# Causal attention: softmax sums and weighted values on four column groups, the raw product carried out by ScalarE and multiplied later by GpSimd

## What was changed

The sums: each matmul against the ones has 32 output columns instead of 64. The sums of the two heads over query columns 0 to 255 go to partition groups 0 to 31 and 32 to 63, those over columns 256 to 511 to groups 64 to 95 and 96 to 127, so bank 7 holds 128x256 sums where it held 128x512. That is six matmuls of at most 256 columns where it was four of 128 and 384.

The product with the values: each head's 64 value columns are split in two parts of 32, written to partition group 2·part+head. That is 16 matmuls of 32 output columns for eight of 64, with the same moving data and the same widths (512, 384, 256, 128).

After it: ln, exp and the first step of the inverse work on 128x256; the second step is two operations of 64x256; DMA moves each half of the inverse to the other 64 partitions (two transfers per unit of 64 partitions x 1 KB); ScalarE copies the negated product from bank 6 to attn_t (128x512) at the start of the next slot; GpSimd multiplies attn_t by the inverse (128x512). VectorE's multiplication is gone. The rows of Wo and of the values' bias are permuted to suit.

```diff
             def sums(v):
                 pe.wait_ge(added, 4 * v + 4)
                 if has(v + 2):
                     pe.wait_ge(v_out, v + 3)
                 elif v:
+                    pe.wait_ge(neg_out, v)
+                for h in (0, 1):
+                    mm(su[QUARTER[h], 0:T], ones64[:, 0:Q], p_of(v, 0, h, 0, T), start=True, stop=True)
+                for h in (0, 1):
+                    mm(su[QUARTER[2 + h], :], ones64[:, 0:Q], p_sum[:, v % 2, h, T:3 * T], start=True, stop=True)
+                for h in (0, 1):
+                    last = mm(su[QUARTER[h], T:2 * T], ones64[:, 0:Q], p_sum[:, v % 2, h, 0:T], start=True, stop=True)
+                last.then_inc(sum_done, 1)
+
+            def weigh(v):
+                pe.wait_ge(masked, 3 * v + 3)
+                if not has(v + 2):
                     pe.wait_ge(o_out, v)
-                for h in (0, 1):
-                    mm(su[HALF[h], 0:T], ones64[:, :], p_of(v, 0, h, 0, T), start=True, stop=True)
-                for h in (0, 1):
-                    last = mm(su[HALF[h], T:S], ones64[:, :], p_sum[:, v % 2, h, :], start=True, stop=True)
-                last.then_inc(sum_done, 1)
-
-            def weigh(v):
-                pe.wait_ge(masked, 3 * v + 3)
                 for j in range(NT):
-                    for h in (0, 1):
-                        last = mm(o_ps[HALF[h], j * T:S], v_nat[:, v // 2 % 2, j, v % 2, HALF[h]], p_of(v, j, h, 0, S - j * T),
-                                  start=(j == 0), stop=(j == NT - 1))
+                    for part in (0, 1):
+                        for h in (0, 1):
+                            last = mm(o_ps[QUARTER[2 * part + h], j * T:S],
+                                      v_nat[:, v // 2 % 2, j, v % 2, h * D + part * Q:h * D + (part + 1) * Q],
+                                      p_of(v, j, h, 0, S - j * T), start=(j == 0), stop=(j == NT - 1))
                 last.then_inc(o_done, 1)
...
                 if part == 0:
                     if v >= 3:
                         pe.wait_ge(o_out, v - 2)
+                        pe.wait_ge(neg_out, v - 2)
...
+            def carry(v):
+                b, p = place(v)
+                act.wait_ge(o_done, v + 1)
+                nc.scalar.activation(attn_t[:, p, b * S:(b + 1) * S], o_ps, ACT.Copy, scale=-1.0).then_inc(o_out, 1)
+
             def slot(u):
+                if has(u - 2):
+                    carry(u - 2)
                 if has(u):
                     exponentials(u, 0)
                     exponentials(u, 1)
...
                     inverse(u - 1)
-                    normalise(u - 1)
...
                 dve.wait_ge(err_out, v + 1)
-                if v:
-                    dve.wait_ge(o_out, v)
-                V.scalar_tensor_tensor(out=r_neg[:, :], in0=su, scalar=2.0, in1=r_near[:, :],
-                                       op0=ALU.subtract, op1=ALU.mult).then_inc(neg_out, 1)
-
-            def normalise(v):
-                b, p = place(v)
-                dve.wait_ge(neg_out, v + 1)
-                dve.wait_ge(o_done, v + 1)
-                V.scalar_tensor_tensor(out=attn_t[:, p, b * S:(b + 1) * S], in0=o_ps, scalar=-1.0,
-                                       in1=r_neg[:, :], op0=ALU.mult, op1=ALU.mult).then_inc(o_out, 1)
+                if v >= 2:
+                    dve.wait_ge(product_out, v - 1)
+                for n in (0, 1):
+                    last = V.scalar_tensor_tensor(
+                        out=r_neg[HALF[n], v % 2, n * S // 2:(n + 1) * S // 2], in0=su[HALF[n], :], scalar=2.0,
+                        in1=r_near[HALF[n], :], op0=ALU.subtract, op1=ALU.mult)
+                last.then_inc(neg_out, 1)
...
                 if has(u):
-                    for part in range(3):
-                        sum_keys(u, part)
+                    sum_keys(u, 0)
+                if has(u - 2):
+                    product(u - 2)
+                if has(u):
+                    sum_keys(u, 1)
+                    sum_keys(u, 2)
+
+            def product(v):
+                b, p = place(v)
+                attn = attn_t[:, p, b * S:(b + 1) * S]
+                pool.wait_ge(o_out, v + 1)
+                pool.wait_ge(neg_out, v + 1)
+                pool.wait_ge(crossed[v % 2], 32 * (v // 2 + 1))
+                nc.gpsimd.tensor_tensor(attn, attn, r_neg[:, v % 2, :], ALU.mult).then_inc(product_out, 1)
...
+            def cross(v):
+                sp.wait_ge(neg_out, v + 1)
+                for n in (0, 1):
+                    cols = slice(n * S // 2, (n + 1) * S // 2)
+                    sp.dma_start(r_neg[HALF[1 - n], v % 2, cols], r_neg[HALF[n], v % 2, cols]).then_inc(crossed[v % 2], 16)
+
             sp.wait_ge(filled, 1)
             for v in range(UNITS):
                 rows(v)
+                if has(v - 2):
+                    cross(v - 2)
```

More of the change, by code:

```diff
@@ L13 @@
 HALF = [slice(0, D), slice(D, 2 * D)]
+Q = D // 2
+QUARTER = [slice(Q * g, Q * (g + 1)) for g in range(4)]
 C = 77
@@ L59, in self_attention @@
         p_sum = sb("p_sum", [128, 2, 2, S - T])
-        ln_sum = sb("ln_sum", [128, S])
-        r_near = sb("r_near", [128, S])
-        r_neg = sb("r_neg", [128, S])
+        ln_sum = sb("ln_sum", [128, S // 2])
+        r_near = sb("r_near", [128, S // 2])
+        r_neg = sb("r_neg", [128, 2, S])
         ones64 = sb("ones64", [128, D])
@@ L71, in self_attention @@
         o_ps = banks[:, 6, :]
-        su = banks[:, 7, :]
+        su = banks[:, 7, 0:S // 2]
         x_in = [sem(f"x_in{b}") for b in range(B)]
@@ L87, in self_attention @@
             sem(n) for n in "x_nat_in bias_done keys_done keys_hi_out keys_out bias_out x_out y_done prep".split())
-        masked, added = sem("masked"), sem("added")
+        masked, added, product_out = sem("masked"), sem("added"), sem("product_out")
+        crossed = [sem(f"crossed{n}") for n in (0, 1)]
         CONSTS = 16 * 2
@@ L166, in sums @@
                 elif v:
-                    pe.wait_ge(o_out, v)
+                    pe.wait_ge(neg_out, v)
                 for h in (0, 1):
-                    mm(su[HALF[h], 0:T], ones64[:, :], p_of(v, 0, h, 0, T), start=True, stop=True)
+                    mm(su[QUARTER[h], 0:T], ones64[:, 0:Q], p_of(v, 0, h, 0, T), start=True, stop=True)
                 for h in (0, 1):
-                    last = mm(su[HALF[h], T:S], ones64[:, :], p_sum[:, v % 2, h, :], start=True, stop=True)
+                    mm(su[QUARTER[2 + h], :], ones64[:, 0:Q], p_sum[:, v % 2, h, T:3 * T], start=True, stop=True)
+                for h in (0, 1):
+                    last = mm(su[QUARTER[h], T:2 * T], ones64[:, 0:Q], p_sum[:, v % 2, h, 0:T], start=True, stop=True)
                 last.then_inc(sum_done, 1)
@@ L175, in weigh @@
                 pe.wait_ge(masked, 3 * v + 3)
+                if not has(v + 2):
+                    pe.wait_ge(o_out, v)
                 for j in range(NT):
-                    for h in (0, 1):
-                        last = mm(o_ps[HALF[h], j * T:S], v_nat[:, v // 2 % 2, j, v % 2, HALF[h]], p_of(v, j, h, 0, S - j * T),
-                                  start=(j == 0), stop=(j == NT - 1))
+                    for part in (0, 1):
[3 more added lines that the diff above has]
+                                      p_of(v, j, h, 0, S - j * T), start=(j == 0), stop=(j == NT - 1))
                 last.then_inc(o_done, 1)
@@ L339, in _ @@
                     split_x(u // PAIRS + 1)
-            steps["scalar"] = exponentials, reciprocal
+            steps["scalar"] = exponentials, reciprocal, carry
         @block.vector
@@ L441, in _ @@
                     split_x(u // PAIRS + 1)
-            steps["vector"] = inverse, normalise
+            steps["vector"] = (inverse,)
         @block.gpsimd
@@ L508, in _ @@
                 slot(u)
-            steps["gpsimd"] = sum_keys, add_bias
+            steps["gpsimd"] = sum_keys, add_bias, product
         @block.sync
@@ L537, in _ @@
                     sp.dma_start(kept["x_s"][:, :, :, :], x_nat).then_inc(x_nat_in, 16)
-    signals = dict(o_out=o_out, exp_out=exp_out, max_out=max_out, bias_out=bias_out, keys_hi_out=keys_hi_out,
+            cross(LAST - 1)
+            cross(LAST)
+    signals = dict(o_out=o_out, neg_out=neg_out, product_out=product_out, exp_out=exp_out, max_out=max_out, bias_out=bias_out, keys_hi_out=keys_hi_out,
                    keys_out=keys_out, x_out=x_out, prep=prep)
@@ L580, in rest_of_layer @@
             kept[n] for n in "x_s kx_hi kx_lo fkq sc_r sc_20 sc_p neg_sel halves".split())
-        o_out, exp_out, max_out, bias_out, keys_hi_out, keys_out, x_out, prep = (
-            signals[n] for n in "o_out exp_out max_out bias_out keys_hi_out keys_out x_out prep".split())
+        o_out, neg_out, product_out, exp_out, max_out, bias_out, keys_hi_out, keys_out, x_out, prep = (
+            signals[n] for n in "o_out neg_out product_out exp_out max_out bias_out keys_hi_out keys_out x_out prep".split())
```

(28 more changed lines are left out.)

## The computation

```python
q = jnp.einsum('bse,hed->bhsd', x, Wq) + bq[None, :, None, :]
k = jnp.einsum('bse,hed->bhsd', x, Wk) + bk[None, :, None, :]
v = jnp.einsum('bse,hed->bhsd', x, Wv) + bv[None, :, None, :]
scores = jnp.einsum('bhsd,bhtd->bhst', q, k) / jnp.sqrt(jnp.float32(DH))
causal = jnp.tril(jnp.ones((seq_len, seq_len), dtype=bool))
scores = jnp.where(causal[None, None, :, :], scores, -jnp.inf)
attn = jax.nn.softmax(scores, axis=-1)
out = jnp.einsum('bhst,bhtd->bhsd', attn, v)
out = out.transpose(0, 2, 1, 3).reshape(x.shape[0], seq_len, NUM_HEADS * DH)
return out @ Wo + bo
```

## The kernel as it stood

| | |
|---|---|
| time, three runs | 421.54, 421.7, 421.75 us |
| time of the profiled execution | 420.25 us |
| its span | 418.5 us |
| PE busy | 383.1 us (92%) |
| DVE busy | 307.4 us (73%) |
| ACT busy | 237.4 us (57%) |
| POOL busy | 239.7 us (57%) |
| share of the chain that ended last: PE | 77% |
| share of the chain that ended last: DVE, ACT | 11%, 6% |

### Its profile

How to read it: one execution, slowest core, us unless ns; L and a number is a source line. 1 busy time by engine, 2 the same in 40 slices (tenths; PEclk the granted TensorE clock), 3 DMA queues, 4 the chain that set the end, 5 groups by cost and what they waited for, 6 DMA issues and landing times.

```text
span 418.5 us, 9900 instructions
## 1 busy us (share of the span) xinstructions
PE 383.1 (92%) x3698; PEld 276.6 (66%) x3698; DVE 307.4 (73%) x924; ACT 237.4 (57%) x352; POOL 239.7 (57%) x338
## 2 busy tenths in 40 slices
PE   3789999999999999999999999799999999998821
PEld 1587677776777767777677777667876865544410
DVE  0667888778887788887887788784536636789896
ACT  2356655566566665576655665464321356787941
POOL 3368785566655666666656667375825422132775
PEclk9989999999999999999999999899999999999985
DMA  7112011010103100000000000000000000000001
GB/s 254 22 8 53 3 17 27 4 8 5 5 4 80 26 1 3 2 4 3 1 2 2 2 3 2 0 2 3 3 0 2 2 2 0 2 2 2 25 27 52
DMA packets 41568, 6.96 MB, mean 17 GB/s; under 512 B 38320, under 2 KB 40240, under 8 KB 41392
## 3 DMA queue, kind: packets, MB, share of 16 engines
q1 hardware_dynamic: 41520, 6.32, 9.4%
HBM read 5.12 MB, written 1.05 MB: 15 GB/s over the span
## 4 chain that ended last, share of the span: by engine, by line
PE 77%; DVE 11%; ACT 6%; issue 3%; DMA 1%; SPq 0%; POOLq 0%; POOL 0%; DVEq 0%; ACTq 0%
PE banks L178 14%; PE banks L152 14%; PE banks L220 10%; PE banks L704 7%; PE banks L197 5%; PE banks L136 4%; PE banks L158 4%; PE banks L171 4%; PE banks L748 3%; PE banks L761 3%; PE banks L169 2%; PE banks L727 2%; ACT probs L292 1%; DVE unused L358 1%; PE banks L684 1%
## 5 line engine op out<-in xcount | busy, mean ns | idle before, releaser
L292 ACT ACTIVATE probs<-banks 128x768 f32<-128x768 f32 (+1 forms) x96 | 84.9, 885 | 106.4 <-PE banks L158 106.4
L358 DVE CUSTOM_DVE_ANT_0 unused<-banks,neg_mask 128x512 bf16<-128x512 f32 (+3 forms) x256 | 112.6, 487 | 27.6 <-PE banks L136 26.2
L457 POOL TENSOR_SCALAR_AFFINE_SELECT probs<-probs 128x256 f32<-128x256 f32 x128 | 51.1, 412 | 104.7 <-ACT probs L292 101.4
L178 PE MATMUL banks<-probs,v_nat 128*64 128x256 f32 (+3 forms) x512 | 74.5, 433 | 0.0
L178 PEld LDWEIGHTS banks<-probs,v_nat 128*64 128x64 f32 x512 | 36.6, 137 | 45.3 <-issue 40.4
L903 POOL TENSOR_TENSOR rstd<-var_e,halves 128x4 f32<-128x4 f32 (+1 forms) x16 | 14.4, 898 | 60.1 <-DVE var_e L979 59.8
L152 PE MATMUL banks<-q_hi,k_hi 64*128 64x256 f32 (+3 forms) x256 | 44.1, 336 | 1.6 <-ACT probs L292 1.6
L367 DVE SCALAR_TENSOR_TENSOR q_lo<-banks,bias_qk,q_hi 128x512 fp32r<-128x512 f32 x32 | 24.0, 751 | 28.4 <-ACT q_hi L311 28.4
L158 PE MATMUL banks<-shift,ones_r 64*128 64x256 f32 (+3 forms) x256 | 41.9, 320 | 1.5 <-DMA shift<-neg_max 1.5
L152 PE MATMUL banks<-q_lo,k_hi 64*128 64x256 f32 (+3 forms) x256 | 42.2, 322 | 0.0
L152 PE MATMUL banks<-q_hi,k_lo 64*128 64x256 f32 (+3 forms) x256 | 42.1, 321 | 0.0
(11 more groups left out here) (125 smaller groups left out, 833.9 us busy)
## 6 DMA issues: line engine op xcount, KB each, us to landing
shift<-neg_max SPq DMA_DIRECT2D x256, 0.5 KB, 2.0
attn_t<-w_qkv SPq DMA_DIRECT2D x1, 1344.0 KB, 7.2
attn_t<-xT SPq DMA_DIRECT2D x4, 256.0 KB, 7.4
x_s<-x_nat SPq DMA_DIRECT2D x1, 1024.0 KB, 5.0
wo_s<-wo SPq DMA_DIRECT2D x1, 512.0 KB, 4.2
out<-y_out SPq DMA_DIRECT2D x2, 256.0 KB, 2.8
out<-y_out SPq DMA_DIRECT2D x4, 128.0 KB, 1.7
neg_mask<-causal SPq DMA_DIRECT2D x1, 256.0 KB, 4.0
```

The lines of the kernel that those rows point to most:

```text
L178: last = mm(o_ps[HALF[h], j * T:S], v_nat[:, v // 2 % 2, j, v % 2, HALF[h]], p_of(v, j, h, 0, S - j * T), start=(j == 0), stop=(j == NT - 1))
L292: nc.scalar.activation(probs[:, v % 2, AT[j]:AT[j] + 2 * n].rearrange("p (h s) -> p h s", h=2), st[:, :, 0:n], ACT.Exp, scale=D ** -0.5).t ...
L358: last = V.tensor_tensor_reduce(out=unused[:, h, at:at + n], in0=mx[:, h, at:at + n], in1=neg_mask[:, S - n:S], scale=-1.0, scalar=3.0e38, ...
L457: return nc.gpsimd.affine_select(out=blk, in_=blk, compare_op=ALU.is_ge, fill=0.0, base=0, pattern=pattern + [[1, T]], channel_multiplier=-1)
```

## Timing with the edit

Run time went down by 3.3%.

The changed kernel takes 408.07 us (median of 4 runs, 407.55 to 408.58), the kernel before 421.73 us on the same chip (421.54 to 422.74): ratio 0.9672, 95% interval 0.9651 to 0.9693, 13.7 us less. The profiled execution spans 406.4 us; before it was 418.5 us.

A forecast was written before the change was run, and what follows sets the result against it. The prediction took TensorE to bound the self-attention: from 421.7 us, minus 4 us for its sums and product and 1 us for fewer waits on VectorE, it expected near 417 us, within 409 to 425 us.

The forecast's parts named there:

- these two terms: Self-attention: TensorE's sums and product save about 4 us in 32 units; fewer waits of TensorE for VectorE save about 1 us.
- TensorE as the only bound: Self-attention slots: only a change in TensorE's own time, or a new wait of it, counts.
- the moved work's worth: Work moved off VectorE to ScalarE and GpSimd may shorten TensorE's few waits for VectorE by about 1 us.
- Four groups side by side: Product with the values: four 32-column groups run together, so 32 instructions stay near 2.15 to 2.3 us by width alone.
- The floor: Sums and product: 0.055 us per narrow instruction; sums save 0.36 us, product loses 0.23, net 0.13 us per unit.
- a smaller floor at 32 columns: Sums and product: if both go by width, 0.4 us per unit is saved and the time is about 409 us.
- ScalarE and GpSimd: Moved work mostly fits holes: ScalarE's copy about 0.65 us in 1.95 us idle, GpSimd's product 1.29 us in 1.25 us idle.

## Afterwards

### Why the direction was right and the gain nearly three times too small

The prediction was 417 us, 4.7 us less, within 409 to 425 us; measured were 408.07 us, 13.7 us less.

**The main cause.** In each regular slot TensorE needs 0.46 us less for the softmax sums: the 12 instructions of 32 output columns on four column groups take 0.46 us from their start to the product's, where 8 of 64 output columns on two groups took 0.92 us. TensorE bounds the slots, and a slot fell from 8.61 to 8.14 us. To have all of this, two other parts of the change were needed: the split product, and the work taken off VectorE. With only TensorE's part changed, both the sums and the product, the kernel took 413.02 us (ratio 0.9803, 0.9781 to 0.9824) with slots of 8.35 us; the whole change has 0.9672 (0.9651 to 0.9693) and 8.14 us. So narrow sums and product bring about 8.3 us, and the moved work another 1.3% or 5.5 us. In the profiled executions, from the first product to the last, the two are 6.7 and 5.2 us; the rest of the 8.3 us lies mostly ahead of the first product and was not explained. The prediction had these two terms at 4 and 1 us, and each is short by more than 4 us.

**TensorE as the only bound: right for the kernel before, incomplete for the one after.** The prediction counted TensorE's own time and valued VectorE's relief at 1 us of waits. But VectorE stood right behind. In the kernel before it ended its multiplication (L405) 0.06 us before it started the next maxima (L358), and those start 0.49 us after their matmul (L136):

```profile
210.29 0.69 DVE L405 SCALAR_TENSOR_TENSOR attn_t<-banks,r_neg 128x512 f32<-128x512 f32 x1
210.55 0.44 PE L136 MATMUL banks<-k_hi,q_hi 64*128 64x512 f32 x2
211.04 0.69 DVE L358 CUSTOM_DVE_ANT_0 unused<-banks,neg_mask 128x512 bf16<-128x512 f32 x1
```

In the changed kernel VectorE has been idle for 0.67 us when the maxima's matmul comes, and starts them as long after it, 0.49 us. So in the kernel before it was in time, with 0.06 us to spare. When TensorE's slot shrinks by more than that, VectorE comes late: with only the sums narrowed it started the maxima 0.62 us after their matmul, and with sums and product narrowed and nothing moved 0.78 us. In this last kernel TensorE's weight loads wait for VectorE twice in a slot, 0.21 us for its reading of bank 6 and 0.22 us for its maxima, and the slot is 8.35 us where the whole change has 8.14 us. This step, the moved work's worth, was sized at 1 us and measured at 5.5 us. No run moved one piece of the work alone, so how the 5.5 us divide among the shorter operations on the sums, the multiplication that is gone and ScalarE's earlier reading of bank 6 stays open. "PSUM Bottleneck" in the Trainium skill's page "TensorEngine Tiling (Array Packing)" says that after a fourfold speedup of TensorE by tiling the copy out of PSUM may become the bottleneck, and advises using both ScalarE and VectorE for it. The trace agrees as to the direction, though only the sums became twice as fast here: the slot is 0.21 us shorter with ScalarE reading bank 6, and GpSimd and DMA had their share in the relief.

**Moving the work is worth nothing by itself.** With all of it moved and the product split, but the wide sums put back, the kernel took 423.21 us with slots of 8.74 us; with only the product split, and nothing moved, 423.71 us and 8.76 us. The two savings are not additive: relief of VectorE brings nothing while TensorE needs the longer slot, and once TensorE is faster VectorE holds it.

**Four groups side by side: right.** The prediction took from the cross-attention's 16 instructions in 1.85 us that four groups of 32 columns run together. The product's 32 instructions take 2.16 us in the chain, where 16 took 2.15 us.

**The floor: wrong, and the larger part of the miss on TensorE.** The prediction charged every narrow instruction at least 0.055 us, read from pairs of 128 moving columns that start 0.11 us apart. It made 0.66 us of the sums and 2.38 us of the product, 0.13 us saved per unit; measured are 0.46 and 2.26 us from start to start, after 0.92 and 2.25 us, so 0.45 us saved in all. Those pairs have stationaries of 128 columns. With 32 of the 128 stationary columns and the same moving ones, they started 0.06 us apart, and that kernel took 404.06 us. And the sums cut into 32 instructions of 64 columns took 0.47 us, 0.015 us each. The prediction named this case, a smaller floor at 32 columns with 0.4 us saved per unit, and gave 409 us for it, but did not take it as the likeliest. That 409 us lies so near is partly luck: it comes from TensorE's saving alone, without the 1 us for the moved work, and TensorE's part alone measured 413.02 us. The lower end of the range was this same figure, so the range had no room for both terms.

**What it did not see: the two TensorE parts need each other.** The product split alone made the kernel slower, 423.71 us (ratio 1.0049, 1.0028 to 1.0070). With the sums narrow and the product wide, the product's weight loads began 0.22 us after the last sums' start, together with its first matmul; with both narrow they began 0.1 us before that start and the matmul 0.11 us after. So a change of width between the two costs 0.11 us. "Key Properties" on the same page of the Trainium skill says that changing the tiling mode, and not just the tile, drains TensorE; the trace agrees, with 0.10 to 0.11 us at this border. The run with only the sums narrowed took 416.21 us with slots of 8.35 us, 0.21 us more than the changed kernel's. The border is 0.11 us of that, the wide product behind it 0.04 us, and 0.06 us lies in the rest of the slot. The kernel with both parts narrow and nothing moved has slots of 8.35 us too, but from another cause: there the sums and the product take no longer than in the changed kernel, and the waits for VectorE make up all of it.

**ScalarE and GpSimd: right.** ScalarE's copy takes 0.60 us and ends before the next exponentials' scores are ready (0.43 us idle behind it). GpSimd's product takes 1.29 us, after a wait of 0.77 us for the DMA, and delays nothing that TensorE waits for in a regular slot. The prediction's reading that both fit into holes held.

### What to carry to other kernels

Before taking time off the bounding engine, look in its slot for the engine that goes from one operation to the next with no idle bracket where it takes over the other's result: it is the next bound, whatever its busy share (73% here), and moving its work brings something only once the first engine is faster. Read the cost of a narrow matmul from one with the same stationary width, since a spacing seen with 128 stationary columns may be that of the load. Narrow neighbouring stages of TensorE together, so that the loads of one still run under the matmuls of the other.

### What the runs showed of the hardware

- On four column groups, 32 f32 instructions of 32 x 64 columns took 0.47 us, 0.015 us from start to start on average. "Instruction Overhead" in the Trainium skill's page "TensorEngine Tiling (Array Packing)" says that each matmul has an overhead of about 60 cycles, so that one column takes as long as 60. Spread over four groups no such cost shows in this trace: twelve instructions of 128 and 256 columns and 32 of 64 take the same time to 0.01 us. On each single group an instruction started only every 0.059 us, so the run does not show what one group alone would need.
- fp32r pairs of 64 rows and 128 moving columns start 0.11 us apart with 128 stationary columns and 0.06 us with 32.
- Going from stationaries of 32 columns to 64 or back cost 0.10 to 0.11 us, during which no weight load of the next stage was seen.
- VectorE's operation on 64 partitions x 256 took 0.43 us (0.86 for two), as much as one on 128 x 256 (0.42 us): splitting over partitions saves nothing.
